# Moving work between engines and batches in a Flamingo block with a mixture of experts on one core

## The chip, the cores and the metric

The kernel runs on one core of a Trainium2 chip. A core has five engines, each of which runs its own list of instructions strictly in order: TensorE (PE, matrix products and transposes), VectorE (DVE), ScalarE (ACT), GpSimd (POOL) and SyncE (SP, which here only issues DMAs). An engine waits for another by a semaphore; while it waits, everything that stands behind the wait in its list waits too. The metric is the device time of one execution in microseconds, the median of several runs.

## The reference

All arrays are fp32: 8 batches of 512 rows of 256 columns. The kernel computes two stages.

```python
def flamingo(x, ctx):
    x = x + tanh(g_xattn) * cross_attention(layernorm(x), ctx)     # 16 heads of 16, 256 keys
    return x + tanh(g_ffn) * ffn(layernorm(x))

def ffn(X):                                                        # (8, 512, 256)
    nx = rmsnorm(X, g1)
    Q, K, V = nx @ Wq.T, nx @ Wkc.T, nx @ Wvc.T                    # 4 heads of 64, one shared K and V
    X = X + softmax(Q @ K.T * scale) @ V @ Wo.T
    xf = rmsnorm(X, g2)
    topw, topi = top_k(softmax(xf @ Wr.T + expert_bias), 2)        # 2 of 8 experts for each row
    combine = sum(one_hot(topi, 8) * softmax(topw))
    shared = (silu(xf @ sW1.T) * (xf @ sW3.T)) @ sW2.T             # every row
    routed = sum over e of combine[:, e] * ((silu(xf @ eW1[e].T) * (xf @ eW3[e].T)) @ eW2[e].T)
    return X + shared + routed
```

The kernel computes the routed part for the chosen rows alone: it ranks the rows of each expert, scatters them into a buffer in expert order, runs 72 tiles of 128 rows, and gathers the results.

## The kernel before

The execution has five stretches. Cross attention takes the first 600 us. Then the self attention runs as eight "bodies", one for each batch, preceded by a short lead-in; bodies 2 to 5 are one loop, the others are written out. The "late" stage computes the shared expert for the eight batches, followed by the 72 tiles of the routed experts and the final sums.

A body has 8 units (u = 0 to 7): a unit is one tile of 128 queries for two of the four heads. PE does for each unit the transposes of the probabilities (`L1230`, "turn"), the products with the values (`L1244`), the scores of a unit three ahead (`L1261`), and in three places A, B, C between them the tasks of the table `TASKS`: X, K, Q, V for the next batch, W (output projection, W0 and W1, `L1206`), Y and L for the batch before (transposes of the experts' rows `L1212`, router logits `L1218`), and N (the ranks, `L1473`, `L1475`) two batches behind. All tasks write one PSUM bank in turn, so a task waits until the result of the one before has been read (`freed`). DVE does for each unit the maxima (`L1095`), half of the copies of the turned probabilities (`L1138`) and the division by the row sums (`L1105`). Its other work stands between: the residual sums `add_res` (`L1114`) at u = 2 and 3, which wait for W0 and W1 and free the bank for the next task; `normalize_moe` (`L1088`), which makes the experts' rows `xn2`; and 16 small "routing steps", placed by the table `ROUTE_AT`: maxima over the logits, one-hot choices, ranks, softmax weights, and in step 15 the last columns of `x_rows`. ACT does the exponentials (`L1030`), the other half of the copies (`L1037`), copies of the tasks' results and the squares for the norm (`L1018`).

The experts' products use an fp32 operand split in two parts: a high part (`w_high`, a cast on ACT, `L1715`) and a low part (`w_low`, the difference on DVE, `L1767`, 128 x 384 in four pieces for each expert). In body b the weights of expert b-1 are loaded and split. SP holds the loads: `load_x` (the input of the layernorm two batches ahead), `w_free`, which waits until the low part of the expert before is made and so stands ahead of the loads of the residuals (`load_res`) and of the weights (`load_w`), `store_xf`, `copy_rows` (`L1483`: two copies of `xn2` into `x_rows`) and `store_base`. Between body 0 and body 1 (`join`) stand the loads of `const_loads`, the last of which fills 1032 KB of the routed rows' buffer with blanks. POOL computes `sa_xf` (`L963`), the two roots, and `scatter`: eight indirect DMAs (`L1497`) for a batch, which wait for `copy_rows` and routing step 15 and set `x_rows` free.

The late stage is written out by hand on every engine. For batch b PE runs `up` twice (`L1884`, f = 0 and 1) and `down` (`L1897`), in the order up(b,0), down(b-1), up(b,1). Between them ACT does `silu` (`L1727`), DVE `gated` (`L1777`), ACT `hd_high`, DVE `hd_low` (`L1782`). The input of a batch is loaded into one buffer (`load_x`, `L1621`), split by `xd_high` on ACT (`L1722`) and `xd_low` on DVE (`L1772`); the next load waits for this split. SP's loads of the late inputs stand in one list with `copy_rows` of batches 6 and 7 and with a wait for the last scatter. In the list of DVE, `tables` (which rows each tile takes) stands in batch 4.

## Time and profile before

| | us |
|---|---|
| median of 3 runs (lowest to highest) | 1335.55 (1334.6 to 1337.24) |
| the profiled execution | 1338.18 |
| its span, first to last instruction | 1336.3 |
| cross attention and lead-in | 0 to 628 |
| bodies 0 to 7 | 628 to 1003 |
| late stage | 1003 to 1100 |
| 72 tiles, final sums | 1100 to 1336 |

PE is busy for 87% of the span, DVE for 69%, ACT for 51%, POOL for 22%. In the lists below a row of a timeline gives the start and the length of an instruction (or of several alike, xN); the bracket at its end is the idle time of the engine ahead of it and what ended it. Body 3 is the stretch from 775.3 to 821.3 us; U is the first `up`, at 1003.05 us.

### The profile page before, as it was taken

The numbers are of one execution on the slowest core, as the hardware profiler recorded it, in microseconds if no ns is written. First come the engines' busy times: TensorE is split into PE (matmuls) and PEld (weight loads), VectorE is DVE, ScalarE is ACT, GpSimd is POOL, SyncE is SP. The second block draws the span as 40 slices with busy tenths as digits, with TensorE's granted clock in tenths as the row PEclk, the third lists the DMA queues.
The fourth block names the chain that finished last, engine by engine and source line by source line (L and its number), as shares of the span: only waits on it lengthen the run. The fifth ranks groups of instructions, "written<-read, shape, count | busy, mean of one in ns | idle before, by whom it ended". The sixth has DMA issues, their size and how long they took to land.

```text
span 1336.3 us, 23977 instructions
## 1 busy us (share of the span) xinstructions
PE 1164.9 (87%) x6640; PEld 738.3 (55%) x6641; DVE 916.6 (69%) x2143; ACT 682.3 (51%) x1503; POOL 297.0 (22%) x530
## 2 busy tenths in 40 slices
PE   3899999999999999988879889888889879999970
PEld 2344545455454545443555566556568657888860
DVE  4777777777777786743657678667766556666655
ACT  2166666665656565656535545555645334444430
POOL 1001001010101010033220633541233203444440
PEclk9599999999999999989988999999989889999995
DMA  4313332322323232222044144233437432333329
GB/s 111 80 26 73 64 89 64 84 59 61 76 62 87 63 87 64 65 66 72 17 121 148 50 150 166 98 109 140 155 104 266 140 103 65 103 96 101 99 77 375
DMA packets 68823, 134.82 MB, mean 101 GB/s; under 512 B 13216, under 2 KB 37152, under 8 KB 68768
## 3 DMA queue, kind: packets, MB, share of 16 engines
q1 hardware_dynamic: 61088, 112.05, 29.6%
...
## 4 chain that ended last, share of the span: by engine, by line
PE 61%; DVE 17%; issue 6%; DMA 6%; ACT 4%; SPq 3%; POOL 1%; DVEq 1%; ACTq 0%; POOLq 0%
PE at_ps_s L632 10%; PE at_ps_o L655 8%; PE at_ps_s L1944 8%; PE at_ps_t L643 6%; DVE xa_row_max L516 6%; PE at_ps_m L1931 2%; DVE sa_neg_max L1095 2%; PE at_ps_t L1230 2%; PE at_ps_m L612 2%; PE at_ps_m L1194 2%; PE at_ps_m L1206 2%; PE at_ps_m L579 2%; PE at_ps_o L1244 2%; DMA mo_xT<-x_moe_scratch 2%; DMA mo_y_in<-rows_y_scratch 2%
## 5 line engine op out<-in xcount | busy, mean ns | idle before, releaser
L516 DVE TENSOR_REDUCE xa_row_max<-at_ps_s 128x1 f32<-128x512 f32 x512 | 329.6, 686 | 145.4 <-PE at_ps_s L632 144.3
L412 ACT ACTIVATE xa_probs<-at_ps_t 128x512 f32<-128x512 f32 x512 | 285.1, 597 | 187.0 <-PE at_ps_t L643 186.1
L632 PE MATMUL at_ps_s<-xa_k_slab,xa_q_slab 96*128 96x512 f32 x512 | 249.1, 493 | 19.7 <-DMA xa_q_slab<-xa_q_lo 8.8
L643 PE MATMUL at_ps_t<-xa_q_slab,xa_k_slab 100*128 100x512 f32 x512 | 211.1, 416 | 0.4 <-ACT xa_probs L412 0.4
L632 PEld LDWEIGHTS at_ps_s<-xa_k_slab,xa_q_slab 96*128 96x128 f32 x512 | 100.6, 197 | 184.5 <-DVE xa_row_max L516 151.1
L655 PE MATMUL at_ps_o<-xa_probs,xa_v_aug 128*32 128x512 f32 x1024 | 137.2, 608 | 1.0 <-ACT xa_probs L412 0.9
L643 PEld LDWEIGHTS at_ps_t<-xa_q_slab,xa_k_slab 100*128 100x128 f32 x512 | 97.8, 192 | 23.9 <-ACT xa_probs L412 11.8
L333 POOL TENSOR_TENSOR xa_tick<-xa_tick 128x1 f32<-128x1 f32 x40 | 7.7, 192 | 452.0 <-PE at_ps_o L655 372.7
L1230 PEld LDWEIGHTS at_ps_t<-xa_ident,sa_probs 128*128 128x128 f32 x512 | 61.3, 149 | 48.0 <-DVE sa_probs L1105 32.7
L1230 PE MATMUL at_ps_t<-xa_ident,sa_probs 128*128 128x128 f32 x512 | 72.9, 289 | 16.0 <-DVE sa_probs L1105 16.0
L1752 ACT ACTIVATE mo_s_act<-at_ps_s 128x256 f32<-128x256 f32 x72 | 27.7, 385 | 106.5 <-PE at_ps_s L1944 106.5
L1037 ACT COPY sa_pT<-at_ps_t 128x512 f32<-128x512 f32 x64 | 37.4, 584 | 76.7 <-PE at_ps_t L1230 76.5
L939 POOL TENSOR_TENSOR sa_tick<-sa_tick 128x1 f32<-128x1 f32 x80 | 15.7, 201 | 271.5 <-DVE sa_mv L1074 161.8
L1244 PE MATMUL at_ps_o<-sa_pT,sa_values 128*64 128x128 f32 x1024 | 75.1, 292 | 0.0
L1706 POOL DMA_INDIRECT rows_y_scratch<-mo_stage,mo_dest_u x72 | 70.9, 985 | 16.8 <-POOL mo_tick L1704 8.9
L1497 POOL DMA_INDIRECT rows_x_scratch<-ro_x_rows,mo_slots x64 | 67.5, 1054 | 19.1 <-issue 19.1
L1852 DVE TENSOR_TENSOR mo_h_full<-mo_s_act,at_ps_s 128x256 f32<-128x256 f32 x72 | 30.3, 421 | 59.8 <-ACT mo_s_act L1752 59.8
L1244 PEld LDWEIGHTS at_ps_o<-sa_pT,sa_values 128*64 128x64 f32 x1024 | 58.7, 144 | 10.5 <-issue 7.2
L1944 PE MATMUL at_ps_s<-mo_w_hi,mo_x_hi 128*128 x144 | 58.3, 405 | 6.5 <-DVE mo_x_lo L1830 4.5
L1095 DVE TENSOR_REDUCE sa_neg_max<-at_ps_m 128x1 f32<-128x512 f32 x64 | 41.1, 685 | 30.5 <-PE at_ps_m L1261 30.4
L1105 DVE TENSOR_SCALAR sa_probs<-sa_probs,sa_r_inv 128x512 f32<-128x512 f32 x128 | 59.1, 503 | 2.3
L1944 PE MATMUL at_ps_s<-mo_w_lo,mo_x_hi 128*128 x144 | 57.5, 399 | 0.0
...
## 6 DMA issues: line engine op xcount, KB each, us to landing
...
xa_k_slab<-xa_k_hi SPq DMA_DIRECT2D x128, 64.0 KB, 2.4
...
```

Of the source, the lines that this page charges most:

```text
L412: act.activation(probs[:, i % 8, :], ps_t[:, i % T_BANKS, :], ACT.Exp, scale=DK ** -0.5).then_inc(exp_done, 1)
L516: dve.tensor_reduce(row_max[:, par, t, c:c + 1], ps_s[:, i % S_BANKS, :], AX.X, ALU.max).then_inc(max_done, 1)
L632: pe.matmul(ps_s[:, i % S_BANKS, :], q_slab[0:96, 2 * p + c // 2, t * P:(t + 1) * P], k_slab[0:96, HP * p + c, :], start=True, stop=True). ...
L643: pe.matmul(ps_t[:, i % T_BANKS, :], k_slab[0:100, HP * p + h, c * P:(c + 1) * P], q_slab[0:100, 2 * p + h // 2, :], start=True, stop=True ...
L655: mm = pe.matmul(ps_o[32 * j:32 * j + 32, :], v_aug[:, c, HP * p + j, :], probs[:, (HP * k + j) % 8, :], start=(c == 0), stop=(c == QT - 1 ...
L1095: dve.tensor_reduce(neg_max[:, v % 4, a:a + 1], score_bank(v, a), AX.X, ALU.max, negate=True)\
L1105: dve.tensor_scalar(probs[:, v % 4, a, :], probs[:, v % 4, a, :], r_inv[:, a:a + 1], None, ALU.mult)\
L1230: mm = pe.transpose(ps_p[:, a, c * P:(c + 1) * P], probs[:, u % 4, a, c * P:(c + 1) * P], ident[:, :])
L1244: mm = pe.matmul(ps_o[KC * a:KC * a + KC, t * P:(t + 1) * P], values[:, c, :], pT[:, v % 2, a, c, :], start=(c == 0), stop=(c == QT - 1), ...
L1497: pool.indirect_dma_start(rows_x, bass.IndirectOffsetOnAxis(ap=slots[:, j, t:t + 1], axis=0), x_rows[:, j, t, :], None).then_inc(scattered ...
L1706: pool.indirect_dma_start(rows_y, bass.IndirectOffsetOnAxis(ap=dest_u[:, n:n + 1], axis=0), tile_y(n), None)\
L1944: mm = pe.matmul(ps_h[0][:, u % 2, :], x[:, 0, u % 2, h * P:(h + 1) * P], w[:, bass.ds(values[u + 2] + h * 2 * F, 2 * F)], start=(n == 0), ...
```

## The change

The weights' low part goes from DVE to POOL as one instruction for an expert (128 x 1536); for the last two experts it stands behind both last scatters. The casts `w_high` stand at u = 1, 2, 4, 6 (they stood at 3 to 6). `normalize_moe` goes from DVE to ACT, four instructions at u = 5. The routing steps move to other places, mostly behind the divisions, the weights' steps (now 5 to 9) ahead of the ranks' steps (now 10 to 14); `take_logits` goes to u = 0 of the body after, the ranks N to u = 4. `copy_rows` goes one body later, behind the weights' load, and `const_loads` to body 6. In the late stage the input of a batch is split two batches ahead, between `gated(b,1)` and `hd_low(b,1)`; the steps of the last two batches are regrouped. The core of the diff:

```diff
+    ROUTE_AT = {(0, "divided"): [0, 1], (2, "divided"): [2, 3, 4], (3, "divided"): [5, 6, 7], (4, "max"): [8, 9],
+                (4, "turned"): [10, 11], (4, "divided"): [12], (5, "divided"): [13, 14, 15]}
...
                 experts["load_w"](sp, b - 1, 0)
+            if lo < -1:
+                route["copy_rows"](sp, b - 2, xn2, (xn2_ready, b - 1))
+            if hi == 1:
+                experts["const_loads"](sp)
...
             if lo < 0:
-                route["copy_rows"](sp, b - 1, xn2, (xn2_ready, b))
                 store_base(b - 1)
...
             cross["all_stored"](sp)
-            experts["const_loads"](sp)
...
                 rms(b - 1)
+                experts["w_low"](pool, b - 1, 0, bear_wait)
             if lo < -1:
                 route["scatter"](pool, b - 2)
...
+        def normalize_moe(b):
+            act.wait_ge(rms_step, 2 * b + 2)
+            past(act, moe_turned, 2 * b)
+            past(act, route["rows_copied"], 32 * b)
+            for t in range(QT):
+                ins = act.mul(xn2[:, t, :], x2[:, t, :], rms2[:, 1, t:t + 1])
+            ins.then_inc(xn2_ready, 1)
...
-                if u in (0, 2) and lo < -1:
-                    route["exponentials"](act, b - 2, u // 2)
                 if u in (2, 3) and lo < 0:
                     square_sums(b - 1, u - 2)
-                if u in (3, 4, 5, 6) and lo < 0:
-                    experts["w_high"](act, b - 1, 0, u - 3)
+                if u in (1, 3) and lo < -1:
+                    route["exponentials"](act, b - 2, u // 2)
+                if u in (1, 2, 4, 6) and lo < 0:
+                    experts["w_high"](act, b - 1, 0, (1, 2, 4, 6).index(u))
+                if u == 5 and lo < 0:
+                    normalize_moe(b - 1)
...
         load_x(sp, 2)
+        route["copy_rows"](sp, B - 2, late["xn2"], (late["xn2_ready"], B - 1))
         w_free(sp, N_W - 1, 0)
...
         load_base(2, 5)
+        load_x(sp, 4)
         route["copy_rows"](sp, B - 1, late["xn2"], (late["xn2_ready"], B))
-        load_x(sp, 4)
         load_x(sp, 5)
...
+    def w_low(pool, e, k, bear_wait):
+        pool.wait_ge(hi_ready, PIECES * e + PIECES)
+        bear_wait(11 if not isinstance(e, int) or e < B - 1 else e + 13 - B)
+        at = bass.ds(e * W_ALL, W_ALL)
+        pool.tensor_tensor(w_lo[:, at], stage[:, k, :], w_hi[:, at].bitcast(F32), ALU.subtract).then_inc(lo_ready, 1)
...
             for b in range(3, B):
                 ex["gated"](dve, b, 0)
                 ex["hd_low"](dve, b, 0)
                 if b == 3:
-                    routing(B - 1, 5, 6, 7, 8, 9, 10, 11, 12)
-                if b + 1 < B:
-                    ex["xd_low"](dve, b + 1)
+                    routing(B - 1, 10, 11, 12, 13, 14, 15)
                 ex["add_shared"](dve, b - 1)
                 ex["gated"](dve, b, 1)
+                if b + 2 < B:
+                    ex["xd_low"](dve, b + 2)
                 ex["hd_low"](dve, b, 1)
```

The first place is DVE in body 6, from the end of u = 2 to u = 4 (line numbers of after are up to eight higher: `L1095` is `L1100`, `L1105` is `L1110`, `L1114` is `L1119`, `L1138` is `L1146`). Before:

```order
L1446 TENSOR_SCALAR mo_first<-mo_ratio 128x4
L1449 RECIPROCAL mo_first<-mo_first 128x4
L1138 COPY sa_pT<-at_ps_t 128x512
L1453 TENSOR_SCALAR ro_x_rows<-mo_first,sa_gate 128x4
L1454 COPY ro_x_rows<-mo_dest 128x8
L1455 SCALAR_TENSOR_TENSOR ro_x_rows<-mo_ratio,sa_gate,mo_first 128x4
L1102 RECIPROCAL sa_r_inv<-sa_r_sum 128x2
L1105 TENSOR_SCALAR sa_probs<-sa_probs,sa_r_inv 128x512 x2
L1114 TENSOR_TENSOR sa_x_146<-at_ps_m,sa_xf_res 128x512
L1767 TENSOR_TENSOR mo_w_lo<-mo_stage,mo_w_hi 128x384
L1095 TENSOR_REDUCE sa_neg_max<-at_ps_s 128x1 x2
L1138 COPY sa_pT<-at_ps_t 128x512
```

After:

```order
L1418 TENSOR_REDUCE mo_total<-mo_weight 128x4
L1421 RECIPROCAL mo_total<-mo_total 128x4
L1424 SCALAR_TENSOR_TENSOR mo_apart<-mo_weight,mo_total 128x4
L1119 TENSOR_TENSOR sa_x_146<-at_ps_m,sa_xf_res 128x512
L1100 TENSOR_REDUCE sa_neg_max<-at_ps_s 128x1 x2
L1428 TENSOR_SCALAR mo_first<-mo_ratio 128x4
L1431 RECIPROCAL mo_first<-mo_first 128x4
L1146 COPY sa_pT<-at_ps_t 128x512
L1434 TENSOR_TENSOR mo_at<-at_ps_m,mo_count 128x32
L1438 TENSOR_TENSOR mo_count<-at_ps_m,mo_count 128x8
L1107 RECIPROCAL sa_r_inv<-sa_r_sum 128x2
L1110 TENSOR_SCALAR sa_probs<-sa_probs,sa_r_inv 128x512 x2
```

The low part of the weights is gone from behind the second residual sum, so that the maxima of u = 4 follow it; the steps that wait for ACT (`mo_first`, which reads ACT's second exponential `mo_ratio`) and for the ranks (`mo_at`) now stand in u = 4, and the steps of the softmax ahead of the residual sum.

The second place is POOL in body 6 (`mo_tick` opens a scatter). Before:

```order
L939 TENSOR_TENSOR sa_tick<-sa_tick 128x1
L969 TENSOR_SCALAR sa_rms_142<-sa_sq_sum 128x4
L971 TENSOR_TENSOR sa_rms_142<-sa_rms_142,sa_neg_half 128x4
L1494 TENSOR_TENSOR mo_tick<-mo_tick 128x1
L1497 DMA rows_x_scratch<-ro_x_rows,mo_slots 34816x258 x8
```

After:

```order
L941 TENSOR_TENSOR sa_tick<-sa_tick 128x1
L971 TENSOR_SCALAR sa_rms_142<-sa_sq_sum 128x4
L973 TENSOR_TENSOR sa_rms_142<-sa_rms_142,sa_neg_half 128x4
L941 TENSOR_TENSOR sa_tick<-sa_tick 128x1
L1771 TENSOR_TENSOR mo_w_lo<-mo_stage,mo_w_hi 128x1536
L1496 TENSOR_TENSOR mo_tick<-mo_tick 128x1
L1499 DMA rows_x_scratch<-ro_x_rows,mo_slots 34816x258 x8
```

The subtraction of the whole weight stands between the root and the scatter; a second `sa_tick` ahead of it carries its wait.

The third place is DVE in batch 4 of the late stage (`mo_x_lo` is the low part of a batch's input: before that of batch 5, after that of batch 6). Before:

```order
L1777 TENSOR_TENSOR mo_h_full<-mo_s_act,at_ps_s 128x512
L1782 TENSOR_TENSOR mo_h_lo<-mo_h_full,mo_h_hi 128x512
L1772 TENSOR_TENSOR mo_x_lo<-mo_xT,mo_x_hi 128x1024
L1789 SCALAR_TENSOR_TENSOR mo_acc<-at_ps_m,sa_gate,mo_acc 128x512 x2
L1777 TENSOR_TENSOR mo_h_full<-mo_s_act,at_ps_t 128x512
L1782 TENSOR_TENSOR mo_h_lo<-mo_h_full,mo_h_hi 128x512
L1804 CAST mo_blank_at<-mo_count 128x8
```

After:

```order
L1780 TENSOR_TENSOR mo_h_full<-mo_s_act,at_ps_s 128x512
L1785 TENSOR_TENSOR mo_h_lo<-mo_h_full,mo_h_hi 128x512
L1792 SCALAR_TENSOR_TENSOR mo_acc<-at_ps_m,sa_gate,mo_acc 128x512 x2
L1780 TENSOR_TENSOR mo_h_full<-mo_s_act,at_ps_t 128x512
L1775 TENSOR_TENSOR mo_x_lo<-mo_xT,mo_x_hi 128x1024
L1785 TENSOR_TENSOR mo_h_lo<-mo_h_full,mo_h_hi 128x512
L1807 CAST mo_blank_at<-mo_count 128x8
```

The split moves from behind `mo_h_lo` of f = 0 to ahead of `mo_h_lo` of f = 1, which `down(4)` on PE reads, and it is that of one batch further on.

## Rows read from the trace of the kernel before

**Rows 1.** The cores: span, mean granted clock of TensorE.
```profile
core 0: 1336.3 us, clock 0.946
```

**Rows 2.** Windows (length, busy PE PEld DVE ACT POOL, clock): body 1, body 3, late.
```profile
673.90:727.00 53.10, 41.53 (x290) 27.21 (x291) 31.27 (x73) 25.30 (x63) 11.39 (x23) 0.89 0.39 122
...
775.30:821.30 46.00, 40.01 (x298) 26.19 (x297) 35.03 (x105) 25.62 (x65) 19.60 (x32) 1.00 0.36 131
...
1003.00:1100.40 97.40, 82.10 (x448) 69.64 (x444) 59.36 (x150) 42.01 (x68) 19.07 (x21) 0.91 0.52 171
```

**Rows 3.** Timeline at body 1's start: start us, us, engine line op, [idle before <-releaser].
```profile
677.64 0.73 SPq L1637 DMA_DIRECT2D rows_x_scratch<-in_blank  x1
...
678.47 0.60 SPq L869 DMA_DIRECT2D sa_xt<-x_scratch  x1
...
689.05 1.41 DVE L1069 BATCH_NORM_STATS2 sa_stats<-sa_xt 128x6 f32<-128x256 f32 x4 [8.23 <-DMA sa_xt<-x_scratch]
...
694.35 3.76 PE L1206 MATMUL at_ps_m<-sa_wo,sa_oT 128*128 128x256 f32 x8 [8.76 <-DVE sa_x L1114]
```

**Rows 4.** Timeline of PE in body 3, rows with a wait.
```profile
789.61 1.99 PE L1206 MATMUL at_ps_m<-sa_wo,sa_oT 128*128 128x256 f32 x8 [1.65 <-DVE sa_x L1114]
...
796.98 1.98 PE L1194 MATMUL at_ps_m<-sa_xnT,sa_wq 128*128 128x512 f32 x4 [1.22 <-DVE sa_x L1114]
...
804.67 1.09 PE L1230 MATMUL at_ps_t<-xa_ident,sa_probs 128*128 128x128 f32 x8 [0.83 <-DVE sa_probs L1105]
...
814.35 1.09 PE L1230 MATMUL at_ps_t<-xa_ident,sa_probs 128*128 128x128 f32 x8 [1.04 <-DVE sa_probs L1105]
...
818.86 1.92 PE L1218 MATMUL at_ps_m<-sa_wr,sa_moeT 128*128 128x8 f32 x16 [0.90 <-ACT sa_moeT L1006]
```

**Rows 5.** Timeline of ACT and DVE in body 3.
```profile
800.03 0.42 ACT L1018 ACTIVATE sa_squares<-sa_x 128x256 f32<-128x256 f32 x1
...
801.10 0.56 DVE L1767 TENSOR_TENSOR mo_w_lo<-mo_stage,mo_w_hi 128x384 f32 x1 [4.17 <-ACT mo_w_hi L1715]
```

**Rows 6.** Groups by line, DVE in body 3: busy us, mean ns | idle before.
```profile
L1767 DVE TENSOR_TENSOR mo_w_lo<-mo_stage,mo_w_hi 128x384 f32 x4 | 2.2, 558 | 5.8 <-ACT mo_w_hi L1715 5.8
...
L1088 DVE TENSOR_SCALAR sa_xn<-sa_x,sa_rms 128x256 f32<-128x256 f32 x4 | 1.3, 375 | 0.0
```

**Rows 7.** Groups by line, POOL's wide elementwise work, whole span.
```profile
L963 POOL TENSOR_SCALAR sa_xf<-sa_xt,sa_mv,sa_r_small 128x256 f32<-128x256 f32 x32 | 39.3, 1237 | 0.0
...
L350 POOL TENSOR_TENSOR xa_x_bias<-xa_x_res,xa_gated_bo 128x256 f32<-128x256 f32 x32 | 22.4, 728 | 79.9 <-DMA xa_x_res<-in_x 79.9
```

**Rows 8.** Timeline, POOL beside DVE at the start of the self attention.
```profile
616.30 2.47 POOL L963 TENSOR_SCALAR sa_xf<-sa_xt,sa_mv,sa_r_small 128x256 f32<-128x256 f32 x2
...
617.56 1.68 DVE L1080 TENSOR_SCALAR sa_xn<-sa_xt,sa_mv,sa_r_small 128x256 f32<-128x256 f32 x4
```

**Rows 9.** Timeline of the late stage, all engines.
```profile
998.94 1.30 SPq L1483 DMA_DIRECT2D ro_x_rows<-sa_xn  x2
...
1003.05 0.51 PE L1884 MATMUL at_ps_s<-mo_x_hi,mo_w_hi 128*128 128x512 f32 x1
...
1038.25 1.57 SPq L1483 DMA_DIRECT2D ro_x_rows<-sa_xn  x2
...
1047.59 0.80 PE L1884 MATMUL at_ps_s<-mo_x_hi,mo_w_hi 128*128 128x512 f32 x1 [3.83 <-DVE mo_x_lo L1772]
...
1052.43 0.98 POOL L1497 DMA_INDIRECT rows_x_scratch<-ro_x_rows,mo_slots  x1 [0.48 <-issue]
...
1062.11 0.39 PE L1897 MATMUL at_ps_m<-mo_w_hi,mo_h_hi 128*128 128x256 f32 x1 [0.27 <-DVE mo_h_lo L1782]
...
1064.40 9.89 SPq L1621 DMA_DIRECT2D mo_xT<-x_moe_scratch  x2
...
1071.63 1.04 ACT L1722 CAST mo_x_hi<-mo_xT 128x1024 fp32r<-128x1024 f32 x1 [2.46 <-DMA mo_xT<-x_moe_scratch]
...
1073.99 0.80 PE L1884 MATMUL at_ps_s<-mo_x_hi,mo_w_hi 128*128 128x512 f32 x1 [6.13 <-DVE mo_x_lo L1772]
```

More of the change, by code:

```diff
@@ L846, in freed @@
                 "Y": (moe_ready, 2 * b + i + 1), "L": (route["logits_ready"], b + 1),
-                "N": (route["step"], route["steps"] * b + 7)}[kind]
+                "N": (route["step"], route["steps"] * b + 12)}[kind]
     def all_bodies(eng, body, after=None):
@@ L1058, in scalar @@
             all_bodies(act, body)
-            late["scalar"](act, task, copy_o, square_sums)
+            late["scalar"](act, task, copy_o, square_sums, normalize_moe)
         elif k in SIDE:
@@ L1081, in normalize @@
                                   ALU.subtract, ALU.mult).then_inc(xn_ready, 1)
-        def normalize_moe(b):
-            dve.wait_ge(rms_step, 2 * b + 2)
-            past(dve, moe_turned, 2 * b)
-            past(dve, route["rows_copied"], 32 * b)
-            for t in range(QT):
-                ins = dve.tensor_scalar(xn2[:, t, :], x2[:, t, :], rms2[:, 1, t:t + 1], None, ALU.mult)
-            ins.then_inc(xn2_ready, 1)
         def maxima(b, u):
@@ L1134, in body @@
                     maxima(b, u)
+                if u == 0 and lo < -1:
+                    dve.wait_ge(logits_done, b - 1)
+                    route["take_logits"](dve, b - 2, ps_m)
                 routing(b, lo, u, "max")
@@ L1146, in body @@
                     add_res(b - 1, u - 2)
-                if u == 5 and lo < 0:
-                    normalize_moe(b - 1)
                 if u == 6 and hi >= 2:
@@ L1167, in vector @@
             all_bodies(dve, body)
-            late["vector"](dve, add_res, normalize_moe, make_base, logits_done)
+            late["vector"](dve, add_res, make_base, logits_done)
         elif k == STATS_AT:
@@ L1414, in vector @@
         elif n == 5:
+            dve.wait_ge(exp_done, 2 * b + 1)
+            mark(dve.tensor_reduce(total[:, :], weight[:, :, :], AX.X, ALU.add))
+        elif n == 6:
+            done(5)
+            mark(dve.reciprocal(total[:, :], total[:, :]))
+        elif n == 7:
+            done(6)
+            mark(dve.scalar_tensor_tensor(out=apart[:, :], in0=weight[:, :, 1], scalar=-1.0, in1=total[:, :],
+                                          op0=ALU.add, op1=ALU.mult))
+        elif n == 8:
+            dve.wait_ge(exp_done, 2 * b + 2)
+            mark(dve.tensor_scalar(first[:, :], ratio[:, :], 1.0, None, ALU.add))
+        elif n == 9:
+            done(8)
+            mark(dve.reciprocal(first[:, :], first[:, :]))
+        elif n == 10:
             dve.wait_ge(rank_done, b + 1)
@@ L1625, in w_free @@
         if k == 0:
-            past(sp, lo_ready, PIECES * e if not isinstance(e, int) or e < N_W - 1 else PIECES * (e - 1))
+            past(sp, lo_ready, e if not isinstance(e, int) or e < N_W - 1 else e - 1)
     def load_w(sp, e, k):
@@ L2033, in gpsimd, with scalar @@
             route["scatter"](pool, B - 1)
+            pool.wait_ge(route["rows_copied"], 32 * B)
+            pool.wait_ge(late["base_stored"], 16 * B)
+            bear_wait(14)
+            ex["w_low"](pool, B - 1, 1, bear_wait)
+            ex["w_low"](pool, B, 0, bear_wait)
             ex["gpsimd"](pool)
-        def scalar(act, task, copy_o, square_sums):
+        def scalar(act, task, copy_o, square_sums, normalize_moe):
             copy_o(B - 1, 1)
             route["exponentials"](act, B - 2, 0)
+            route["exponentials"](act, B - 2, 1)
             ex["silu"](act, 0, 0)
@@ L2041, in scalar @@
             ex["silu"](act, 0, 1)
+            ex["xd_high"](act, 2)
+            ex["hd_high"](act, 0, 1)
             square_sums(B - 1, 0)
-            ex["hd_high"](act, 0, 1)
             square_sums(B - 1, 1)
-            ex["xd_high"](act, 2)
             ex["silu"](act, 1, 0)
-            route["exponentials"](act, B - 2, 1)
+            normalize_moe(B - 1)
             ex["hd_high"](act, 1, 0)
@@ L2053, in scalar @@
             ex["silu"](act, 2, 0)
-            ex["xd_high"](act, 3)
+            ex["hd_high"](act, 2, 0)
             route["exponentials"](act, B - 1, 0)
-            ex["hd_high"](act, 2, 0)
+            route["exponentials"](act, B - 1, 1)
             ex["silu"](act, 2, 1)
+            ex["xd_high"](act, 4)
             ex["hd_high"](act, 2, 1)
```

98 lines of the change are left out of this document (33 added, 65 removed).

## The prediction

> **What bounds the kernel now.** I read the span first [rows 1]: 1336.3 us, and the profiled execution took 1338.18, so 1.9 us lie around it; it is 2.6 us above the median of 1335.55. I work out a difference against the execution's own rows and take it from the median. The change touches nothing ahead of the self attention, and nothing in the 72 tiles, so next I read the windows of the self attention and the late stage [rows 2]. The reader is to see three things there. In body 3 PE is busy for 40.01 of 46.00 us and DVE for 35.03: PE bounds a body, and only its 5.99 idle us are to be had. Body 1 is 7.1 us longer than body 3 with about the same work (41.53 us of PE), at a granted clock of 0.89 against 1.00. And the late stage has PE busy for 82.10 of 97.40 us.
>
> Then I read the waits. Body 1 loses its time in one chain [rows 3]: the load of the next input is issued at 678.47, directly behind the blanks of 1032 KB (677.64); DVE stands still for 8.23 us until it has landed at 689.05; W1 on PE waits for 8.76 us on DVE, and then runs at half clock, 3.76 us for eight matmuls that took 1.99 in body 3 [rows 4]. In body 3 five waits of PE make up 5.64 of the 5.99 us [rows 4]: W1 1.65, Q0 1.22, two turns 0.83 and 1.04, the logits 0.90. Four of them wait for DVE, though DVE idles for 5.8 us in front of the weights' low part in the same body [rows 6], 4.17 of them in one piece [rows 5]: the cast that it needs stands on ACT behind the squares of the second half, which end at about 800.45.
>
> **Body 1: the blanks leave.** With `const_loads` in body 6, the input's load is issued where the first of these loads stood, about 676.3, some 2.2 us sooner and with nothing in front of it. From the stall's start, 689.05 less 8.23, DVE needs it at 680.82; I estimate that it lands at 681 to 682, against 689. The 8.76 us wait shrinks to that of a steady body, 2.2 us as worked out below (-6.6), W1 runs at full clock (-1.8), and the other waits of the body shrink as in the rest (-0.6): -9.0. Where the blanks go, in body 6, SP has nothing behind them but a store, whose reader comes a body later. If they delay it, body 7's loads are late by a few us, which an idle DMA queue of some 40 us covers.
>
> **Bodies 2 to 7.** DVE loses four pieces of w_low (4 x 0.558 = 2.2 us) and four instructions of `normalize_moe` (1.3 us) of its 35.0 [rows 2, 6], and above all its 5.8 us of standing still. What it gains in idle time does not become PE's: I went through one body, in the new order with the old durations. W1 still waits for the first residual sum, which now has steps 2 to 4 in front of it (two or three instructions of about 0.2 us more than stood there): 2.15 us in place of 1.65, since the ranks N have also left u = 1 and PE arrives sooner. Q0 waits 1.05. The two waits of the turns, 0.83 and 1.04, go, since DVE is no longer late behind w_low. At Y0 and Y1 0.4 come in, as `xn2` now comes from ACT behind the copy of Q1; the logits wait 0.65. The sum is 4.25 in place of 5.99 us, and I take -1.6 us for each of six bodies: -9.6.
>
> Three waits are new, with something behind each. Step 8 on DVE, at the start of u = 4, waits for ACT's second exponential, which stands behind the same squares (800.45 in the old times, [rows 5]); the copy of the turned probabilities stands behind it, and for that PE waits. I reckon about 2.4 us of stall on DVE, hidden, since this point is reached 4 us before the old one. The task K on PE waits until step 11 has read the ranks: by hand 26.6 us after the first turn of the body against 27.5, so 0.9 us of room. And `w_free` on SP, which holds the residuals and the weights, waits for POOL's subtraction.
>
> **The price of that subtraction** is in no row: one tensor_tensor of 128 x 1536 on POOL. The nearest rows are a two-input addition of 128 x 256 at 728 ns and a scalar operation of the same size at 1237 [rows 7]; six times these is 4.4 and 7.4 us, and a fixed part would make it less. I take 4.4, since the first is the same operation. POOL is busy for 19.6 us of 46 [rows 2], so it fits; it starts when the last cast (u = 6) is done and ends close to the first turn of the next body. The weights, loaded behind it, are wanted by the first cast at the end of u = 1, some 8 to 11 us on (a unit is 46.00 / 8 = 5.75 us); a load of this size took 7 us from issue to use in the late stage [rows 9]. At 7.4 us they come 3 us later, at the edge of what ACT's idle time covers. Below 4.4 the bodies gain nothing more. The Trainium skill (GPSIMD Engine Reference, section 3.1) gives 4497 ns for a two-input operation of 2048 fp32 on POOL. That makes an estimate of 3.4 us for 1536; no row here has the operation at that size, and the sum below would be 1 us smaller by it, as the last scatters start sooner.
>
> On ACT, `normalize_moe` costs four multiplications; the nearest row is a square of 128 x 256 at 0.42 us [rows 5], the same four took DVE 0.375 each [rows 6], so 1.5 to 1.7 us, in a body where ACT is busy for 25.6 of 46 us.
>
> **The late stage** loses. I count from the first `up`, U = 1003.05 [rows 9]. The subtraction for expert 6 stands in POOL's list ahead of the scatter of batch 5; it waits for the last cast of body 7 and ends at about U - 0.5, so that the scatter runs from there to U + 10, where it was over before copy_rows(6) was issued at 998.94. That copy now goes at U + 12 to 13, lands 4 us later, and routing step 15 and `normalize_moe` of batch 7 wait for it: +1.25 at Y0. Batch 3's input is now split ahead of `hd_high(1,1)`, and its load stands behind the store of the base, at U + 21.5, so that it lands at U + 26: I get a stall of 3.5 us at the logits and `down(1)`. Against this, batch 4's input is no longer late: -3.83 of waiting and about -2 of half clock behind it [rows 9]. Batch 6's input is the large term. Its load was issued at 1064.40 behind the last scatter (from 1052.43), its cast began at 1071.63, and PE waited for 6.13 us at 1073.99 in front of up(6,0). By hand the new scatter starts 2 us sooner, the load is issued at U + 60, and the input has landed at U + 67. But it now stands in front of `hd_low(4,1)`, so `down(4)` waits for it, which ran at 1062.11 = U + 59.06: it starts at U + 70.5 (landing, 1.0 cast, 1.2 difference, 0.7 for the low part of h). The stall falls in front of `down(4)` and `up(5,1)`, which formerly ran ahead of it; they take 5.7 us. Where up(6,0) followed at U + 70.94 there are now 5.7 us of work before it. With some 0.85 us for each split inside the chain from `silu` to `hd`, partly hidden, the end comes at U + 103.5 against U + 97.3: +6, with bounds of 0 (each load 6 us sooner than I reckon, so that the stalls only change place) and +12 (scatters later by POOL's 7.4 us, with half clock behind each stall). The tables of the tiles, behind the same stall on DVE, come 10 us later and still 20 us before the tiles.
>
> **The sum:** -9.0 - 9.6 + 6.0 = -12.6; 1335.55 - 12.6 = 1323.0 (by the profiled execution, 1325.6).
>
> **The rivals.** (a) The bodies 2 to 7 give nothing: the wait for the exponential or for step 11 takes the place of those removed. For it speaks that PE's room at K is only 0.9 us; against it that DVE has 9 us more of free time in a body. -9.0 + 6.0 gives 1332.5. A second way to the same time is that POOL's subtraction holds up DVE. In the trace four scalar operations of DVE beside POOL's `L963` took 1.68 us, 0.42 each, while POOL's second instruction ran to 618.77 [rows 8]: DVE was not held until POOL's end, but that POOL instruction has one input, the new one two. If DVE's division for the first turn were held for the rest of a 4.4 us instruction, each body would lose 1.2 to 1.5 us, about what it gains. The Trainium skill (SBUF — State Buffer, "Who interferes with whom") has it that POOL and DVE's second port pair are one lock, held for a whole instruction, and the loser is blocked. What the pair of [rows 8] shows is against such a lock, so of this rival's chance 0.07 is its share.
>
> (b) The late stage doesn't lose: the loads come sooner than by hand, and the stalls only change places. 1335.55 - 18.6 = 1317. For it speaks that POOL, whose scatter is the start of the long chain, has nothing else to do there [rows 2]; against it the order at `down(4)`.
>
> (c) Slower: POOL's subtraction takes 13 us. From about 9 us on, by the working above, the loads behind `w_free` come too late for ACT's first cast at u = 1; ACT then stands, its exponentials behind it, and each us more costs each of the six bodies a us. At 13 us that is 6 x 4 = 24, and with 2 more for the late scatters 1323 + 26 = 1349. It decides from about 11 us, where 6 x 2 us eat up the gain of 12.6. Against it: both rows of POOL's wide operations scale to less [rows 7].
>
> **How the numbers follow.** The forecast, 1323, gets 0.50; (a), 1332.5, 0.20; (b), 1317 and below, 0.17; (c), and a late stage that loses 12 us with (a), 0.13. Differences under 0.2% (2.7 us) can't be told from no change here. Faster: all of the forecast and of (b), and most of (a): 0.80. Same: the rest of (a), 0.08. Slower: 0.12. The range leaves out the far ends of (b) and (c): 1309 to 1337; the likeliest case's own range, from the bounds of the late stage and of the bodies' -1.6 (by +-0.7), is 1316 to 1331.
>
> **What would show it.** Right: body 1 at about 44 us and no wait for the input's DMA; bodies 2 to 6 at 44 to 45 us; no wait of DVE for the casts, but one in front of step 8; the low part on POOL near 4.4 us; the late stage at about 103 us, with the long wait in front of `down(4)`. Wrong: PE waiting for K or for the turns as before, a division of 1 us or more on DVE beside POOL's subtraction, ACT idle at u = 1 for the weights' DMA, or a late stage as short as before.

## The result and the profile after

The changed kernel takes 1331.37 us, median of 12 runs (1326.94 to 1334.75), against 1337.07 (1333.05 to 1341.41) in 12 runs of the kernel before: a ratio of 0.9955, 95% interval 0.9938 to 0.9971, so 6 us faster. Forecast were 12.6 us less. The profiled execution took 1334.75 us with a span of 1332.9.

The windows of the kernel after (length, busy us of PE, PEld, DVE, ACT, POOL with counts, granted clock, DMA share, GB/s) show where the time went. The bodies are cut from the first turn of one to that of the next; the first four rows are bodies 1 to 4, the last is the late stage.

```profile
674.20:715.40 41.20, 38.56 (x290) 25.28 (x288) 30.01 (x64) 26.26 (x67) 14.92 (x25) 1.00 0.25 94
715.40:759.70 44.30, 39.87 (x301) 26.57 (x300) 34.58 (x98) 26.57 (x69) 15.39 (x27) 1.00 0.34 113
759.70:804.90 45.20, 41.34 (x300) 27.71 (x299) 34.67 (x98) 26.69 (x69) 23.33 (x35) 0.96 0.38 134
804.90:849.50 44.60, 39.81 (x300) 26.52 (x299) 35.02 (x98) 26.57 (x69) 23.36 (x35) 1.00 0.37 135
...
979.60:1097.30 117.70, 90.10 (x446) 77.76 (x444) 58.02 (x141) 37.91 (x68) 34.76 (x35) 0.83 0.47 155
```

Beside [rows 2]: body 1 fell from 53 us to 41.2, at full clock. Measured from first turn to first turn in both kernels, body 1 gives 11.6 us and bodies 2 to 7 together 12.2 (48.0, 46.0, 47.3, 47.2, 45.9, 41.9 became 44.2, 45.2, 44.6, 44.5, 43.7, 41.9). The late stage takes 20.3 us more, from first `up` to the end of the last `down` 117.6 in place of 97.3. That is -11.6 - 12.2 + 20.3 = -3.5, and the two profiled executions are 3.4 apart (1338.18 and 1334.75); tiles and cross attention are as before.

In body 3, PE's timeline (start us, us, ..., [idle before <-releaser]) has three waits left where [rows 4] had five:

```profile
775.24 1.99 PE L1208 MATMUL at_ps_m<-sa_wo,sa_oT 128*128 128x256 f32 x8 [2.19 <-DVE sa_x L1119]
782.55 1.98 PE L1196 MATMUL at_ps_m<-sa_xnT,sa_wq 128*128 128x512 f32 x4 [1.15 <-DVE sa_x L1119]
797.82 0.63 PE L1214 MATMUL at_ps_m<-xa_ident,sa_xn 128*128 128x128 f32 x4 [0.47 <-ACT sa_xn L1028]
```

They are those that the hand trace gave: W1 2.19 (2.15 forecast), Q0 1.15 (1.05), Y0 0.47 (0.4 with Y1). The two turns wait no more, and the logits don't either (0.65 forecast). The body is only 0.8 us shorter for it (46.0 to 45.2), as PE's busy time rose from 40.01 to 41.34 us at a granted clock of 0.96 in place of 1.00: the body's first turn took 1.76 us in place of 1.07, with no wait of PE ahead of it. In the profiles of e2 to e6 and e8, whose loop has the same code, body 3 takes 44.1 us.

The late stage on PE, the waits above 1 us:

```profile
996.98 0.58 PE L1900 MATMUL at_ps_m<-mo_w_hi,mo_h_hi 128*128 128x256 f32 x1 [3.85 <-DVE mo_h_lo L1785]
...
1012.75 3.56 PE L1220 MATMUL at_ps_m<-sa_wr,sa_moeT 128*128 128x8 f32 x16 [3.90 <-ACT sa_moeT L1009]
...
1028.51 0.38 PE L1900 MATMUL at_ps_m<-mo_w_hi,mo_h_hi 128*128 128x256 f32 x1 [1.36 <-DVE mo_h_lo L1785]
...
1060.18 0.58 PE L1900 MATMUL at_ps_m<-mo_w_hi,mo_h_hi 128*128 128x256 f32 x1 [12.13 <-DVE mo_h_lo L1785]
1069.55 0.47 PE L1887 MATMUL at_ps_s<-mo_x_hi,mo_w_hi 128*128 128x512 f32 x1 [1.97 <-DVE mo_h_full L1780]
...
1091.71 0.58 PE L1900 MATMUL at_ps_m<-mo_w_hi,mo_h_hi 128*128 128x256 f32 x1 [2.78 <-DVE mo_h_lo L1785]
```

They stand at down(0), at the logits of batch 7, at down(2), at down(4), at up(6,0) and at down(7), where the kernel before waits for 2.78 us too. The second, with 3.9 us, and the one at down(4), with 12.1, were forecast (3.5, and a start of down(4) 11.4 us later than before). The first was not. What it waits for is read on ACT and SP, in the same kernel's timeline:

```profile
981.98 0.41 SPq L1623 DMA_DIRECT2D mo_xT<-x_moe_scratch  x1
...
994.02 1.04 ACT L1725 CAST mo_x_hi<-mo_xT 128x1024 fp32r<-128x1024 f32 x1 [6.27 <-DMA mo_xT<-x_moe_scratch]
...
1050.01 0.44 SPq L1623 DMA_DIRECT2D mo_xT<-x_moe_scratch  x1
...
1057.22 1.04 ACT L1725 CAST mo_x_hi<-mo_xT 128x1024 fp32r<-128x1024 f32 x1 [11.28 <-DMA mo_xT<-x_moe_scratch]
```

Batch 2's input is issued at 981.98, behind the residuals and 1024 KB of the base, and is there 12 us later. Its split now stands ahead of `hd(0,1)`, so down(0) waits for it. The third row is batch 6's input, issued at U + 70 with U = 979.60, where U + 60 was forecast.

### The profile page after: what moved, and what is told of

It reads as the page before. It is cut to its first block, busy times and chain, and to the rows that moved or that the text cites. A ratio compares the mean times of both kernels' runs of the same rounds, so it can differ in the third digit from the quotient of the medians.

```text
span 1332.9 us, 23925 instructions
## 1 busy us (share of the span) xinstructions
PE 1165.2 (87%) x6640; PEld 742.4 (56%) x6641; DVE 910.2 (68%) x2075; ACT 686.0 (51%) x1531; POOL 328.9 (25%) x549
## 4 chain that ended last, share of the span: by engine, by line
PE 66%; DVE 16%; issue 7%; DMA 5%; ACT 3%; SPq 2%; POOL 1%; DVEq 0%; ACTq 0%; POOLq 0%
PE at_ps_s L632 11%; PE at_ps_o L655 8%; PE at_ps_s L1947 8%; PE at_ps_t L643 6%; DVE xa_row_max L516 6%; PE at_ps_t L1232 3%; PE at_ps_m L1263 2%; PE at_ps_m L1934 2%; PE at_ps_m L1196 2%; PE at_ps_m L612 2%; PE at_ps_m L1208 2%; PE at_ps_o L1246 2%; PE at_ps_m L579 2%; PE at_ps_m L1900 2%; DMA mo_xT<-x_moe_scratch 2%
## 5 line engine op out<-in xcount | busy, mean ns | idle before, releaser
L1110 DVE TENSOR_SCALAR sa_probs<-sa_probs,sa_r_inv 128x512 f32<-128x512 f32 x128 | 73.4, 615 | 2.3
L1246 PE MATMUL at_ps_o<-sa_pT,sa_values 128*64 128x128 f32 x1024 | 71.8, 284 | 0.0
L1146 DVE COPY sa_pT<-at_ps_t 128x512 f32<-128x512 f32 x64 | 43.7, 683 | 34.1 <-PE at_ps_t L1232 34.1
L1100 DVE TENSOR_REDUCE sa_neg_max<-at_ps_m 128x1 f32<-128x512 f32 x64 | 41.1, 684 | 32.1 <-PE at_ps_m L1263 32.0
L1246 PEld LDWEIGHTS at_ps_o<-sa_pT,sa_values 128*64 128x64 f32 x1024 | 56.0, 139 | 10.0 <-issue 8.5
```

What stands on the lines that cost most here:

```text
L1110: dve.tensor_scalar(probs[:, v % 4, a, :], probs[:, v % 4, a, :], r_inv[:, a:a + 1], None, ALU.mult)\
L1146: dve.tensor_copy(pT[:, u % 2, 1, :, :].rearrange("p c q -> p (c q)"), ps_p[:, 1, :]).then_inc(p_copied[1], 1)
L1246: mm = pe.matmul(ps_o[KC * a:KC * a + KC, t * P:(t + 1) * P], values[:, c, :], pT[:, v % 2, a, c, :], start=(c == 0), stop=(c == QT - 1), ...
```

## The experiments

Each run is compared with runs of the kernel before on the same chip. The last column is the late stage in its profile, from first `up` to the end of the last `down`.

| run | median us | ratio to before (95%) | late stage us |
|---|---|---|---|
| before | 1337.07 | 1 | 97.3 |
| after | 1331.37 | 0.9955 (0.9938 to 0.9971) | 117.6 |
| e1 blanks moved, on before | 1327.61 | 0.9924 (0.9896 to 0.9953) | 97.1 |
| e2 splits one ahead, on after | 1319.58 | 0.9869 (0.9841 to 0.9898) | 104.2 |
| e3 batch 6's load first, on after | 1323.12 | 0.9907 (0.9873 to 0.9941) | 107.1 |
| e4 e3 and loads by need | 1319.31 | 0.9869 (0.9841 to 0.9897) | 100.8 |
| e5 e2 and last two low parts on DVE | 1317.07 | 0.9841 (0.9804 to 0.9878) | 100.7 |
| e6 e5 and scatter first | 1306.50 | 0.9778 (0.9741 to 0.9815) | 94.5 |
| e7 e2 and four pieces | 1319.22 | 0.9870 (0.9851 to 0.9888) | 103.3 |
| e8 e4 and e5's and e6's edits | 1304.92 | 0.9780 (0.9744 to 0.9817) | 90.6 |
| e9 e1 and low part on POOL | 1375.05 | 1.0294 (1.0258 to 1.0329) | 114.2 |
| e10 e6, batch 6 first, tables in three | 1308.50 | 0.9799 (0.9771 to 0.9826) | 91.8 |
| e11 e8, tables in three | 1309.68 | 0.9797 (0.9762 to 0.9832) | 93.6 |
| e12 e9 and copies later | 1325.24 | 0.9917 (0.9889 to 0.9945) | 101.8 |

**e1, the blanks alone.**

```diff
                 experts["load_w"](sp, b - 1, 0)
+            if hi == 1:
+                experts["const_loads"](sp)
...
             cross["all_stored"](sp)
-            experts["const_loads"](sp)
```

> The kernel before with one edit of the change alone: the loads of the constants and the blanks go to body 6. Theory: they alone cost body 1 its wait for the input's DMA, so body 1 falls from 53 to about 43 us and the time by 9 to 11 us, to about 1327, with all other stretches as before. Rival: body 1 became short only together with the lighter DVE; then the DMA's wait goes but other waits of DVE for the casts come in its place, and the time falls by 5 us or less.

The window of its body 1:

```profile
676.00:719.30 43.30, 38.78 (x290) 25.15 (x289) 31.43 (x72) 25.21 (x63) 11.30 (x23) 1.00 0.31 113
```

43.3 us at full clock, and 8 to 10 us less in all: this one edit gives at least as much as the whole change (the two intervals overlap a little). The remaining 2 us of body 1 come with the lighter DVE, which here still waits 5.9 us for the casts; in e9, with the low part on POOL, body 1 takes 40.7 us.

**e2, the inputs split one batch ahead again.**

```diff
+                if b + 1 < B:
+                    ex["xd_high"](act, b + 1)
                 ex["silu"](act, b, 1)
-                if b + 2 < B:
-                    ex["xd_high"](act, b + 2)
...
```

The splits of batches 2 to 4 on ACT, and `xd_low` on DVE, move likewise.

> The changed kernel with the inputs of the late stage split one batch ahead, where the kernel before had them; all else as changed. Theory A (the splits two ahead stand in front of the low parts of h, and their loads come too late: batches 2, 3 and 6): the late stage falls from 118 to 98 to 103 us and the time by 15 to 20, to about 1313 to 1316. Theory B (POOL's subtraction in front of the scatter of batch 5 delays the copies, and with them everything behind): the late stage stays above 110 us, the time at 1324 or more.

The late stage falls by 13.4 us and the time by 12, where 15 to 20 were expected: theory A holds for most of the 20.3 us lost. Two waits are left that it does not explain, one at Y0 and one at down(4), shown here on PE with what DVE and POOL did at the second:

```profile
999.87 1.09 PE L1214 MATMUL at_ps_m<-xa_ident,sa_xn 128*128 128x128 f32 x4 [5.60 <-ACT sa_xn L1028]
...
1046.51 0.58 PE L1900 MATMUL at_ps_m<-mo_w_hi,mo_h_hi 128*128 128x256 f32 x1 [6.87 <-DVE mo_h_lo L1785]
...
1034.37 0.69 DVE L1785 TENSOR_TENSOR mo_h_lo<-mo_h_full,mo_h_hi 128x512 fp32r<-128x512 f32 x1 [1.67 <-ACT mo_h_hi L1735]
...
1039.16 7.30 DVE L1785 TENSOR_TENSOR mo_h_lo<-mo_h_full,mo_h_hi 128x512 fp32r<-128x512 f32 x1 [0.69 <-ACT mo_h_hi L1735]
...
1038.95 3.44 POOL L1771 TENSOR_TENSOR mo_w_lo<-mo_stage,mo_w_hi 128x1536 fp32r<-128x1536 f32 x1
...
1042.48 3.41 POOL L1771 TENSOR_TENSOR mo_w_lo<-mo_stage,mo_w_hi 128x1536 fp32r<-128x1536 f32 x1
```

The same instruction of DVE, which took 0.69 us a little earlier, takes 7.30 while POOL makes the low parts of the last two experts, and ends 0.6 us after them.

**e3 and e4, the loads.** e3 moves batch 6's load, e4 also those of batches 2 and 3.

```diff
+        load_x(sp, 2)                       # e4
         load_base(0, 2)
-        load_x(sp, 2)
...
+        load_x(sp, 3)                       # e4
         store_base(B - 1)
-        load_x(sp, 3)
...
         load_x(sp, 5)
+        load_x(sp, 6)                       # e3, e4
         sp.wait_ge(*route["scattered"])
...
         load_base(5, B)
-        load_x(sp, 6)
         load_x(sp, 7)
```

> The changed kernel with one DMA issue moved: batch 6's input is loaded ahead of the wait for the last scatter instead of behind it. Theory A: the wait of 12 us in front of down(4) goes with the half clock behind it, the late stage falls to about 103 us and the time by 14 to 16 us, to about 1316. Rival: the next load of that list (batch 7's) or the base takes its place, and the time falls by less than 6 us.

> As the one before, and batch 2's input is loaded ahead of the base's 1024 KB, batch 3's ahead of the store of the last base. Theory A: the waits at down(0) (3.9 us) and at the logits (3.9 us) shrink to 1 us or less, with the half clock behind them: the late stage at 92 to 96 us, shorter than before the change, the time at about 1306 to 1309. Theory B: these two waits stay at 3 us or more, since it is the copies behind the scatter that are late, and the time is that of the run before within 3 us.

e3 takes away the wait at down(4), and 8 us where 14 to 16 were expected; e4 takes away those at down(0) and the logits as well, and only 4 us more. Each step uncovered another wait; in e4 these are on PE, and DVE's tables beside POOL:

```profile
999.59 1.08 PE L1214 MATMUL at_ps_m<-xa_ident,sa_xn 128*128 128x128 f32 x4 [5.42 <-ACT sa_xn L1028]
...
1051.26 0.77 PE L1887 MATMUL at_ps_s<-mo_x_hi,mo_w_hi 128*128 128x512 f32 x1 [6.83 <-DVE mo_h_full L1780]
...
1038.81 3.62 DVE L1809 TENSOR_TENSOR mo_n_steps<-mo_n_expert,mo_steps 128x256 f32<-128x256 f32 x1
...
1042.93 3.07 DVE L1812 TENSOR_TENSOR mo_ends<-mo_n_tiles,mo_upto 128x64 f32<-128x64 f32 x1
```

Theory A missed here: e4 ends 10 us or more above its forecast, and these two waits are 12 us. Y0 waits for the copies, and up(6,0) for DVE, whose tables have two-input steps that stand still beside POOL (3.62 and 3.07 us, 0.43 and 0.22 in the kernel before).

**e5, the last two low parts on DVE.**

```diff
-            ex["w_low"](pool, B - 1, 1, bear_wait)
-            ex["w_low"](pool, B, 0, bear_wait)
...
+                if b in (5, 6):
+                    ex["w_low"](dve, b + 2, (1, 0)[b - 5], None)
```

> Run e2 (changed kernel, inputs split one batch ahead) with one more edit: the low parts of the last two experts go back to DVE, behind batches 5 and 6, one instruction each. Theory L (a two-input instruction of POOL locks out DVE's two-input and scalar instructions on SBUF until it ends): in e2 one h_lo of DVE took 7.29 us beside POOL's two subtractions in place of 0.69, and PE waited 6.87 us for it at down(4). With POOL free there, that instruction takes 0.7 us and the wait goes, with about 2.5 us of half clock behind it: the time falls by 7 to 9 us, to about 1311. Rival (DVE was held by a semaphore that the trace does not show, and only looks busy): the instruction stays long, the time falls by less than 3 us.

The theory holds for the instruction and not for the time. On DVE and PE:

```profile
1039.37 0.69 DVE L1786 TENSOR_TENSOR mo_h_lo<-mo_h_full,mo_h_hi 128x512 fp32r<-128x512 f32 x1 [0.69 <-ACT mo_h_hi L1735]
...
1040.12 0.38 PE L1901 MATMUL at_ps_m<-mo_w_hi,mo_h_hi 128*128 128x256 f32 x1 [0.25 <-DVE mo_h_lo L1786]
...
1050.39 0.80 PE L1888 MATMUL at_ps_s<-mo_x_hi,mo_w_hi 128*128 128x512 f32 x1 [4.38 <-DVE mo_x_lo L1776]
```

0.69 us again, and only 0.25 us of waiting at down(4); but the time falls by 2.5 us alone, where 7 to 9 were expected, since up(6,0) now waits 4.4 us for batch 6's split, with half clock behind it.

**e6, the scatter of batch 5 ahead of the subtraction.**

```diff
                 rms(b - 1)
+                if hi == 0:
+                    route["scatter"](pool, b - 2)
                 experts["w_low"](pool, b - 1, 0, bear_wait)
-            if lo < -1:
+            if lo < -1 and hi > 0:
                 route["scatter"](pool, b - 2)
```

> Run e5 with one more edit: in body 7 POOL issues the scatter of batch 5 ahead of the subtraction for expert 6 instead of behind it. Theory B, as far as it holds: the copies for batch 6 go about 10 us sooner, the experts' rows of batch 7 no longer wait for them, and the wait of 5.6 us at Y0 goes, with the half clock behind it: 5 to 8 us less than e5. Theory A alone (the loads of the inputs set the late stage): less than 2 us.

The time is 10.6 us less than e5's, but only 6.2 of it lie in the late stage (100.7 to 94.5), within the 5 to 8 that theory B had asked for. Another 3.6 lie ahead of the first `up`, mostly in bodies 0, 4 and 7, and are not shown to come from this edit: between the profiles of runs with the same code, body 0 takes from 44.2 to 46.7 us, body 4 44.6 or 45.2, body 7 from 40.2 to 41.9, the longer ones at a lower granted clock (1.00 and 0.96 in body 4, 0.92 and 0.88 in body 7). The copies for batch 6 go at 983.80, U + 9.0 of this run, where e2 had them at 992.58, U + 14.3; the wait at Y0 is gone. So the loss in the late stage had two causes: the splits, with their late loads, and the scatter behind the subtraction.

**e7, POOL's subtraction in four pieces.**

```diff
+        for i in range(PIECES):
+            at = bass.ds(e * W_ALL + i * PIECE, PIECE)
+            ins = pool.tensor_tensor(w_lo[:, at], stage[:, k, i * PIECE:(i + 1) * PIECE], ...)
```

> Run e2 with POOL's subtractions cut into four pieces of 128 x 384 each, eight in a row for the last two experts. If the lock is held by single instructions and DVE gets in between two of them, DVE's h_lo at batch 4 takes 1 to 2 us in place of 7.3, a division in the bodies at most 1.5 us in place of 2.8, and the time falls by 5 to 8 us against e2. If POOL's next instruction takes the lock before DVE, the long instructions stay as in e2 and the time is that of e2 within 2 us, or above it by the cost of more instructions.

DVE's and POOL's rows of the timeline:

```profile
1036.54 8.16 DVE L1788 TENSOR_TENSOR mo_h_lo<-mo_h_full,mo_h_hi 128x512 fp32r<-128x512 f32 x1 [0.69 <-ACT mo_h_hi L1735]
...
1036.34 3.86 POOL L1773 TENSOR_TENSOR mo_w_lo<-mo_stage,mo_w_hi 128x384 fp32r<-128x384 f32 x4
...
1040.32 3.83 POOL L1773 TENSOR_TENSOR mo_w_lo<-mo_stage,mo_w_hi 128x384 fp32r<-128x384 f32 x4
```

And DVE's divisions as a group over the whole span (busy us, mean ns):

```profile
L1110 DVE TENSOR_SCALAR sa_probs<-sa_probs,sa_r_inv 128x512 f32<-128x512 f32 x128 | 62.5, 530 | 2.3
```

The two-input instruction of DVE does not get in between eight pieces in a row: 8.16 us. The divisions, which have one input array, do: their mean falls to 530 ns from 615 in the kernel after. The time is that of e2.

**e8, splits two ahead with the waits removed.** It has the edits of e4, e5 and e6 on the changed kernel.

> The changed kernel with its inputs split two batches ahead, as changed, and four edits: the inputs of batches 2, 3 and 6 loaded as in e4, the scatter of batch 5 ahead of the subtraction, the last two low parts on DVE. Theory: of e4's waits the 5.4 us at Y0 go, and of the 6.8 us at up(6,0), which waits for DVE's tables, the 6 us go that the tables lost beside POOL's subtractions: 10 to 14 us less than e4, about 1307. Rival: splitting two ahead is worse in itself, and the time stays above that of e6.

Its late stage, 90.6 us, is the shortest of all runs, and the time is that of e6, which lacks the earlier loads. So the splits two ahead do no harm that shows once their loads come early; e10 and e11 below, one and two ahead, end within 1.2 us of each other.

**e9 and e12, the bodies.** e9 puts on e1 the low part on POOL alone; e12 adds the copies a body later, as in the change.

```diff
                 rms(b - 1)
+                experts["w_low"](pool, b - 1, 0, bear_wait)      # e9, e12; DVE's four pieces go
...
                 experts["load_w"](sp, b - 1, 0)
+            if lo < -1:
+                route["copy_rows"](sp, b - 2, xn2, (xn2_ready, b - 1))   # e12
...
-                route["copy_rows"](sp, b - 1, xn2, (xn2_ready, b))       # e12
                 store_base(b - 1)
```

> Run e1 (the kernel before with the blanks in body 6) with one more edit of the change: the low parts of the experts in the bodies go to POOL, one instruction each, the last two stay on DVE in the late stage, and casts, routing steps, normalisation and splits stay as before. Theory: the standing of DVE in front of the casts is what cost the turns on PE, so bodies 2 to 6 fall by about 1.5 us each as in the changed kernel, and the scatter of batch 5 behind POOL's subtraction costs some us at Y0 in the late stage: 1318 to 1323 in all, 5 to 10 below e1. Rival: the bodies become shorter only with the routing steps and the normalisation moved as well; then bodies 2 to 6 stay within 0.5 us of e1, and the time at 1326 to 1331.

> Run e9 with one more edit of the change: the copies of the experts' rows go one body later, behind the weights' load (and behind batch 2's input in the late stage). In e9 SP stood at these copies for up to 21 us, waiting for the scatter that POOL issues behind its subtraction, with the next input's load behind it, so that bodies 3 to 6 took 55 us. Theory: with the copies later SP is free, bodies 3 to 6 fall to 43 to 45 us as body 2 did in e9 (42.8), and the time to 1314 to 1320, below the changed kernel; the late stage, with its splits one ahead, has the wait at Y0 of about 5 us that e2 had. Rival: the long bodies come from POOL itself (the subtraction, then the scatter, then the norm of the next input), and stay above 50 us.

Windows of e9, bodies 1 to 4, then SP's waits in its bodies 3 to 6 (what, us in total, times, longest), then windows of e12, bodies 2 to 5:

```profile
675.90:716.60 40.70, 38.51 (x291) 25.29 (x289) 30.67 (x68) 24.92 (x63) 14.96 (x25) 1.00 0.33 123
716.60:759.40 42.80, 39.68 (x300) 26.36 (x300) 34.16 (x102) 25.42 (x65) 16.01 (x27) 1.00 0.25 92
759.40:814.50 55.10, 41.60 (x300) 27.56 (x300) 34.26 (x102) 25.57 (x65) 23.93 (x35) 0.88 0.30 109
814.50:869.40 54.90, 41.41 (x300) 27.44 (x300) 34.19 (x102) 25.57 (x65) 23.57 (x35) 0.91 0.30 110
```

```profile
SPq L1483 <- DMA rows_x_scratch<-ro_x_rows,mo_slots: 84.6, 4, 21.3
```

```profile
716.60:759.40 42.80, 39.68 (x301) 26.35 (x300) 34.15 (x102) 25.39 (x65) 16.02 (x27) 1.00 0.34 117
759.40:805.10 45.70, 41.17 (x301) 27.46 (x300) 34.55 (x102) 25.45 (x65) 23.60 (x35) 0.96 0.36 132
805.10:849.30 44.20, 39.67 (x300) 26.34 (x300) 34.42 (x102) 25.45 (x65) 23.29 (x35) 1.00 0.38 136
849.30:893.70 44.40, 39.77 (x301) 26.44 (x301) 34.49 (x102) 25.45 (x65) 23.49 (x35) 1.00 0.38 137
```

The chain in body 3 of e9, on SP, DVE and PE:

```profile
770.65 1.30 SPq L1483 DMA_DIRECT2D ro_x_rows<-sa_xn  x2
...
773.65 0.62 SPq L869 DMA_DIRECT2D sa_xt<-x_scratch  x1
...
779.07 1.40 DVE L1071 BATCH_NORM_STATS2 sa_stats<-sa_xt 128x6 f32<-128x256 f32 x4 [10.59 <-DMA sa_xt<-x_scratch]
...
784.82 3.78 PE L1206 MATMUL at_ps_m<-sa_wo,sa_oT 128*128 128x256 f32 x8 [11.88 <-DVE sa_x L1116]
```

e9 missed by 55 us, and is the most telling run. In bodies 1 and 2, which but for the last 0.8 us lie ahead of the first scatter (758.61), POOL's subtraction alone shortens the body (40.7 and 42.8, against 43.3 and 47.1 in e1). Bodies 3 to 5 take 55 us, bodies 6 and 7 50.5 and 49.1: SP stands at the copies, up to 21 us each, until the scatter that now follows the subtraction has landed, and the next body's input and residuals stand behind it on SP. Of the 47 us by which e9 is slower than e1, 29 lie in the bodies and 17 in the late stage. e12 takes that away, and bodies 3 to 5 are as long as in the changed kernel (45.7, 44.2, 44.4 against 45.2, 44.6, 44.5). Bodies 2 to 7 together take 265.1 us in e12, 264.1 in the changed kernel and 276.3 in the kernel before. So these two edits together make nearly all of the bodies' gain; what the moved routing steps, casts and normalisation add comes to 1 us in these profiles (body 7 takes 41.9 us against 44.7 in e12, body 2 44.2 against 42.8). The time of e12, 1325 us, is 5 above its forecast; its late stage has the wait at Y0 (5.5 us) that was expected and one of 7.3 us at up(6,0) that was not, though the kernel before waits there for 6.1.

**e10 and e11, the tables in three parts.** Both cut the tables behind `hd_low(4,1)`, `hd_low(5,0)` and `hd_low(5,1)`; e10 also has e3's edit.

> Run e6 (splits one batch ahead, scatter of batch 5 first, last two low parts on DVE) with two more edits: batch 6's input is loaded ahead of the wait for the last scatter, and DVE's 5.8 us of tables are cut into three parts, behind three low parts of h in batches 4 and 5. Theory: the wait of 4.6 us at up(6,0) is the sum of the tables in one piece and of a late load; it goes with 2.4 us of half clock: 1299 to 1301. Rival: the load alone or the tables alone set it, or the parts of the tables make new waits in front of down: 1304 or more.

> Run e8 (splits two batches ahead as in the change, loads by need, scatter first, last two low parts on DVE) with the tables cut into the same three parts. Its waits at up and down from batch 4 on, 0.7 and 1.9 us, go for the most part: 1302 to 1304. If splitting two ahead is no worse in itself than one ahead, it ends within 2 us of the run before; if it is worse, 4 us or more above.

Neither gains: the intervals of e6, e8, e10 and e11 overlap, and both forecasts (1299 to 1301, 1302 to 1304) were missed. In e10 the wait at up(6,0) falls from 4.6 to 2.0 us and the late stage is 2.7 us shorter than e6's, but its first `up` comes 5 us later, after stretches with the same code; e11's late stage is 3 us longer than e8's. What the tables cost can't be told from this.

## Why the prediction was wrong

It said -12.6 us, and -6 were measured; the direction was right, the size less than half.

- **Body 1**: forecast -9.0 for the blanks, measured -9.5 in e1's profile (52.8 to 43.3) and -11.6 with the rest. Right in mechanism, 2.6 us small: the blanks alone give 1.1 us more than the 8.4 of their two terms, the lighter DVE 1.5 more than its 0.6.
- **Bodies 2 to 7**: forecast -9.6, measured -12.2. The waits of one body came out as worked, to 0.1 us at W1, Q0 and Y0. But less waiting is only half of the gain: over bodies 2 to 7 PE's idle time (length less busy time) fell by about 6 us, where 9.6 were forecast, and its busy time by another 6, which the hand trace did not have. It was made on body 3, the shortest of the loop and the one that ran at full clock; the others did not, as bodies 2 and 4 of the kernel before show:

```profile
727.00:775.30 48.30, 42.98 (x304) 28.50 (x303) 35.21 (x105) 25.47 (x66) 20.08 (x32) 0.95 0.36 123
...
821.30:868.70 47.40, 41.70 (x302) 27.58 (x301) 35.31 (x106) 25.49 (x66) 19.73 (x32) 0.97 0.36 129
```

With the change these two run at 1.00, and PE is busy for 39.87 and 39.81 us. That the sum came near the forecast is partly luck. What set the clock there is not shown.
- **The copies a body later** had no term of their own. By e9 and e12 they are what lets POOL take the subtraction at all: without them each of bodies 3 to 5 is 9 to 11 us longer, body 6 7 and body 7 4.
- **POOL's subtraction**: 4.4 us taken, 3.44 measured. Rival (c) asked for 13 us and is out. ACT did stand at u = 1 for the weights' DMA, 5.0 us in body 3, which I had named as a sign of error; PE did not wait for it.
- **The late stage is the step that failed**: forecast +6, bounds 0 to +12, measured +20.3. The splits two ahead were priced for batches 3 and 6, and batch 2, the first that is split in the late stage, was left out. It costs 3.85 us at down(0), and down(0) then runs at half clock (5.45 us in place of 2.98). The logits, down(1) and down(2) run at half clock too, in whole or in part, 4.7 us in all, where the sum had half clock only as a gain of 2 us. Over the late stage PE's idle time rose by 12.3 us and its busy time by 8.0 (82.10 to 90.10, at a granted clock of 0.83 in place of 0.91). So the last scatter starts at U + 57, where the hand trace put it at U + 47.4, and batch 6's load goes 10 us later than forecast, so that down(4) starts at U + 80.6 and not at U + 70.5. The end is 14 us later than forecast. e2 and e4 show that it is the splits and their loads: either edit removes the waits at down(0) and the logits.
- **The scatter behind the subtraction**: +1.25 us at Y0 forecast. In e2, where the splits no longer hide it, Y0 waits for 5.6 us, and with the scatter ahead of the subtraction the late stage is 6.2 us shorter in e6. This term was mis-sized too.
- **The lock between POOL and DVE** got a chance of 0.07 on the strength of [rows 8]. The runs show that POOL's two-input subtraction does hold DVE, and a division of 1 us or more beside it was named as a sign of being wrong. In the kernel after, DVE's divisions and POOL beside them:

```profile
797.17 0.88 DVE L1110 TENSOR_SCALAR sa_probs<-sa_probs,sa_r_inv 128x512 f32<-128x512 f32 x2
...
801.53 3.30 DVE L1110 TENSOR_SCALAR sa_probs<-sa_probs,sa_r_inv 128x512 f32<-128x512 f32 x2
...
800.70 3.45 POOL L1771 TENSOR_TENSOR mo_w_lo<-mo_stage,mo_w_hi 128x1536 f32 x1
```

Two divisions take 3.30 us in place of 0.88. In body 3 PE has no wait for it, as it does Y1 and the logits in that time; in the late stage the lock cost up to 7 us in e2 and e4. [rows 8] could not decide it: the POOL instruction there has one input array and the new one two, and DVE's instruction beside it was another one; which of these counts, no run shows. The Trainium skill (SBUF — State Buffer, "Who interferes with whom") has it that a DVE instruction with two SBUF inputs contends with a POOL instruction that reads SBUF, and that the loser is blocked until the other's end. e2 agrees, with 7.30 us in place of 0.69, and e5 bears it out: with POOL free the instruction takes 0.69 again. e2 and e7 add that the wait can run over two and eight POOL instructions in a row.
- **The rivals**: the measured 1331 us lies next to rival (a)'s 1332.5, but not by its path. (a) had the bodies 2 to 7 give nothing; they gave 12.2 us, and the late stage lost 20.3.
